# Moving one PSUM bank from the score ring to the ring of transposed scores, with banks handed over one by one

## The edit

The score buffer psS becomes a ring of three single banks in place of two pairs; the ring psT has four banks in place of three. A tile's two score banks are signalled and released one by one, so VectorE does three operations on a tile: a maximum of the far part within the first bank, the banded add with maximum, and a maximum of the whole second bank. Each tile now leaves three partial maxima. The waits count banks in place of tiles.

```diff
-    ZR, AR, PR, RR = 3, 8, 8, 3
+    ZR, AR, PR, RR, SR = 3, 8, 8, 4, 3
...
-        mm = ph.sb("mm", [P, AR, 2])
+        mm = ph.sb("mm", [P, AR, 3])
...
-        psS = ph.pb("psS", [P, 2, N])
+        psS = ph.pb("psS", [P, SR, N // 2])
...
-                    if part == 0 and u >= 2:
-
-                        pe.wait_ge(s_h, u - 1)
                     var, k0, width, at = pieces(qt)[part]
-                    ins = nc.tensor.matmul(psS[:, u % 2, at:at + width], QT[0:KR, b, hq * J + j, qt * P:(qt + 1) * P],
+                    n = 2 * u + at // 512
+                    if at % 512 == 0 and n >= SR:
+
+                        pe.wait_ge(s_h, n - SR + 1)
+                    ins = nc.tensor.matmul(psS[:, n % SR, at % 512:at % 512 + width], QT[0:KR, b, hq * J + j, qt * P:(qt + 1) * P],
                                            KT[0:KR, b, hq * 2 + var, k0:k0 + width], start=True, stop=True)
-                    if part == len(pieces(qt)) - 1:
+                    if (at + width) % 512 == 0:
                         ins.then_inc(s_s, 1)
...
-                    dve.wait_ge(s_s, u + 1)
-                    v.reduce_max(mm[:, u % AR, 1:2], psS[:, u % 2, width:N], AX)
-                    v.tensor_tensor_reduce(out=Zb[:, G % ZR, j, 0:width], in0=psS[:, u % 2, 0:width], in1=A[:, u % AR, 0:width], scale=1.0,
+                    dve.wait_ge(s_s, 2 * u + 1)
+                    v.reduce_max(mm[:, u % AR, 1:2], psS[:, 2 * u % SR, width:N // 2], AX)
+                    v.tensor_tensor_reduce(out=Zb[:, G % ZR, j, 0:width], in0=psS[:, 2 * u % SR, 0:width], in1=A[:, u % AR, 0:width], scale=1.0,
                                            scalar=-3e38, op0=ALU.add, op1=ALU.max, accum_out=mm[:, u % AR, 0:1]).then_inc(s_h, 1)
+                    dve.wait_ge(s_s, 2 * u + 2)
+                    v.reduce_max(mm[:, u % AR, 2:3], psS[:, (2 * u + 1) % SR, :], AX).then_inc(s_h, 1)
...
-                    dve.wait_ge(s_h, (G + 1) * J)
+                    dve.wait_ge(s_h, (G + 1) * J * 2)
...
-                        sp.wait_ge(s_h, u - AR + 1)
+                        sp.wait_ge(s_h, 2 * (u - AR) + 1)
```

## The computation

```python
q = q * (1.0 / hd) ** 0.5
scores = jnp.einsum('bhqd,bhkd->bhqk', q, k)
dist = jnp.clip(pos[None, :] - pos[:, None], -127, 127) + 127
scores = scores + jnp.einsum('bhqd,kqd->bhqk', q, E[dist])
attn = jax.nn.softmax(scores, axis=-1)
out = jnp.einsum('bhqk,bhkd->bhqd', attn, v)
```

## Baseline

| what | value |
|---|---|
| median of 3 runs (lowest to highest) | 1492.23 us (1483.85 to 1494.73) |
| profiled execution, its span | 1488.45 us, 1486.6 us |
| 1190 to 1260 us, inside the changed stage: PE, PEld busy | 68.89, 42.40 us of 70 |
| the same: DVE, ACT, POOL busy | 50.76, 51.77, 39.57 us of 70 |
| the same: granted TensorE clock, DMA share | 1.00, 0.65 |
| 960 to 1360 us, weight loads (PEld) waiting for ScalarE to free a ring bank: L678, L620, L642, L684 | 16.9, 14.8 + 7.4, 8.4, 5.8 us |
| the same stretch: DVE L746 waiting for PE L678; DVE L729 waiting for PE L628 | 52.1; 50.3 us |

### Profiler output for the unedited kernel

The page is one execution under the profiler, slowest core; times in us unless marked ns, Lnnn a source line. Parts: engine busy times, 40 slices in busy tenths (PEclk is TensorE's granted clock), DMA queues, the critical chain, the costliest instruction groups (busy, mean ns, idle before and its releaser), DMA issues. The chain is left out here.

```text
span 1486.6 us, 37473 instructions
## 1 busy us (share of the span) xinstructions
PE 1283.3 (86%) x14259; PEld 897.4 (60%) x14259; DVE 898.6 (60%) x2433; ACT 796.1 (54%) x1572; POOL 729.7 (49%) x1348
## 2 busy tenths in 40 slices
PE   5999999889999996217899347999999999999957
PEld 2678888748888885213677223655666566565535
DVE  5656666456666665680233265777777777767552
ACT  3556666546666563000322164777777777777643
POOL 1667767427777760017145414555655555565500
PEclk9999999999999997559899766999999999999979
DMA  7620000062000000711255358877776666666300
GB/s 222 97 43 2 2 2 2 2 131 41 3 2 2 2 2 1 268 64 55 57 112 89 65 119 242 253 226 214 225 207 195 196 191 201 191 196 189 112 1 29
DMA packets 116476, 158.02 MB, mean 106 GB/s; under 512 B 15480, under 2 KB 102392, under 8 KB 114880
## 3 DMA queue, kind: packets, MB, share of 16 engines
q1 hardware_dynamic: 109512, 150.74, 35.7%
q0 software_dynamic: 6784, 4.87, 2.4%
HBM read 87.73 MB, written 67.83 MB: 105 GB/s over the span
## 5 line engine op out<-in xcount | busy, mean ns | idle before, releaser
L354 DVE CUSTOM_DVE_ANT_0 t_Z<-t_psS,a0b_L 128x1024 f32<-128x1024 f32 x256 | 312.0, 1220 | 134.6 <-issue 116.5
L403 ACT ACTIVATE t_Pt<-t_psT 128x512 f32<-128x512 f32 x512 | 278.4, 597 | 196.6 <-PE t_psT L294 195.7
L372 POOL TENSOR_SCALAR t_Z<-t_Z,t_m 128x1024 f32<-128x1024 f32 x256 | 286.7, 1120 | 0.0
L835 ACT ACTIVATE t_Pt<-t_psT 128x512 f32<-128x512 f32 x384 | 215.6, 597 | 131.6 <-PE t_psT L655 65.6
L294 PE MATMUL t_psT<-idf,t_Z 128*128 128x128 f32 x2048 | 272.0, 277 | 0.0
L294 PEld LDWEIGHTS t_psT<-idf,t_Z 128*128 128x128 f32 x2048 | 238.9, 142 | 48.9 <-issue 10.9
L729 DVE TENSOR_REDUCE t_mm<-t_psS 128x1 f32<-128x640 f32 (+1 forms) x256 | 219.0, 856 | 76.3 <-PE t_psS L628 60.3
L628 PE MATMUL t_psS<-a1b_KT,a1b_QT 72*128 72x512 bf16 (+3 forms) x672 | 206.4, 336 | 2.3 <-DVE t_mm L730 2.2
L283 PE MATMUL t_psS<-a0b_KT,a0b_QT 72*128 72x512 bf16 x512 | 155.4, 385 | 5.5 <-PEq L78 3.3
L810 POOL TENSOR_SCALAR t_Zb<-t_Zb,t_neg 128x384 f32<-128x384 f32 (+1 forms) x256 | 138.9, 559 | 6.6
L642 PE MATMUL t_psT<-idf,t_Zb 128*128 128x128 f32 x704 | 135.5, 283 | 0.3 <-ACT t_Pt L835 0.3
(11 more groups left out here) (349 smaller groups left out, 1698.5 us busy)
## 6 DMA issues: line engine op xcount, KB each, us to landing
t_A<-relative_rows SPq DMA_DIRECT2D x192, 192.0 KB, 3.0
relative_rows<-t_rows SPq DMA_DIRECT2D x172, 192.0 KB, 2.3
relative_rows<-hT SPq DMA_DIRECT2D x84, 192.0 KB, 2.4
t_A<-relative_rows SPq DMA_DIRECT2D x64, 128.0 KB, 2.7
a1b_QT<-query_parts SPq DMA_DIRECT2D x24, 192.0 KB
x_B<-in_b SPq DMA_DIRECT2D x1, 4096.0 KB
x_A<-in_a SPq DMA_DIRECT2D x1, 4096.0 KB
a0b_QT<-query_parts SPq DMA_DIRECT2D x6, 576.0 KB
```

The costliest lines, as they stand in the source:

```text
L354: nc.vector.tensor_tensor_reduce(out=Z[:, j, :], in0=psS[:, u % 2, :], in1=L[:, qt, :], scale=1.0, scalar=3e38, op0=ALU.add, op1=ALU.min, ...
L372: nc.gpsimd.tensor_scalar(Z[:, j, :], Z[:, j, :], -1.0, m[:, j:j + 1], ALU.mult, ALU.add).then_inc(s_sub, 1)
L403: nc.scalar.activation(Pt[:, g % 2, j, half * (N // 2):(half + 1) * (N // 2)], psT[:, half_item(u, half) % RR, :], ACT.Exp).then_inc(s_exp, 1)
L835: nc.scalar.activation(Pt[q % PR], psT[:, unit_item(G, i) % RR, :], ACT.Exp).then_inc(s_exp, 1)
```

## Measured

Run time went down by 1.5%.

| | before | after |
|---|---|---|
| median, us (6 runs each, lowest to highest) | 1489.31 (1483.85 to 1494.73) | 1464.96 (1462.64 to 1470.26) |
| profiled execution, its span, us | 1488.45, 1486.6 | 1470.26, 1468.5 |

The ratio is 0.9847, 95% interval 0.9824 to 0.9869: 1.5% faster, some 23 us.

What follows compares the result with a forecast made beforehand. TensorE was taken to set the pace in the second layer's attention, losing 0.4 to 0.6 us a group to waits for ScalarE on the transposed-score ring. The sum was 1492 - 29 + 6 = 1469 us, range 1450 to 1491.

Steps and rivals of the forecast that it cites:

- the base: Whole kernel before the change: 1492 us, from which the forecast subtracts the return and to which it adds the price.
- a return by the longer ring: Second layer's attention: a fourth transposed-score bank lets TensorE run one item further ahead, returning 0.45 us per group, 29 us.
- The price of the shorter score ring: Score ring, four banks to three: may hold TensorE in groups that copy or divide outputs, 0.1 us per group, 6 us.
- VectorE's third operation: Cutting a reduction in two adds at most 0.16 us per tile, 0.6 us per group; VectorE stays behind TensorE.
- The way to the slower side: VectorE becomes the pace; shorter score ring holds TensorE 0.3 us per group beyond the gain: about 1511 us; slower by over 1%: 0.10.
- The length of a group: Second layer's attention: one group of four tiles takes about 7.60 us, 64 groups about 486 us.

## Afterwards

### Why the prediction was right

Forecast were 1469 us and a gain of 1.5%; measured were 1464.96 us and a ratio of 0.9847. Most of the 4 us between them is the base: the forecast took 1492 us from three runs, and six give 1489. The direction and the signs of the two terms, a return by the longer ring and a price of the shorter one, hold. Their sizes hold less well: 29 us were forecast as the return and 33.5 measured, 6 us as the price and 10.6 measured, both by the ratios. That the difference fits so closely, 23 us against 22.9, is in part luck: both terms were too small, and the two misses cancel.

**The main cause: TensorE no longer waits for ScalarE to free a bank of transposed scores.** The forecast said that TensorE sets the pace although it reads busy all the time, because it loses 0.4 to 0.6 us a group in waits for the ring of transposed scores, and that a fourth bank returns about 0.45 us a group, 29 us. With the rest of the change in place and the ring put back to three banks, the kernel took 1501.72 us; with four it takes 1464.96 us. The step is worth 33.5 us by the ratios to the kernel before, 31.0 us (0.49 us a group) in the stretch from the first to the last group. The waits of weight loads for ScalarE fell with it from 73.2 to 8.0 us in 400 us; in the kernel before they were 88.6 us. So the mechanism was right, and its term was a few us short.

That busy time can't show this is also the advice of the Trainium skill's page Perfetto Trace Analysis (Identifying the Most-Contended Engine): matmul busy time misjudges how close a kernel is to its limit, since matmuls are pipelined. The traces agree: 68.89 and 69.05 us of 70 are busy before and after, with 868 and 899 matmuls run. The same page's advice to rotate independent matmul groups through PSUM banks (Matmuls) is what both kernels do; here three against four banks in that rotation make the 33.5 us.

**The price of the shorter score ring** was put at 0.1 us a group, 6 us. With the old ring of transposed scores, three score banks took 1501.72 us and four took 1490.26 us: 11.5 us between the medians and 10.6 us from the first to the last group, nearly twice the term. This is the step that was mis-sized. The forecast looked for it in groups that copy or divide outputs. By the starts of the group maxima, the price lies in the groups that divide and the ones right behind them: 8.6 of 8.8 us in 56 groups. The groups that copy lost nothing. Two such waits lie in one group that divides. In the weight-load timeline after the change (start us, length us, then the idle time before and what ended it), both are of scores for a bank that VectorE's band operation frees:

```profile
1172.51 0.10 PEld L629 LDWEIGHTS t_psS<-a1b_KT,a1b_QT 72*128 72x128 bf16 x1 [0.55 <-DVE t_mm L731]
...
1173.78 0.10 PEld L629 LDWEIGHTS t_psS<-a1b_KT,a1b_QT 72*128 72x128 bf16 x1 [0.56 <-DVE t_mm L731]
```

VectorE's timeline of the same time (start us, length us) shows what came before the first: VectorE sat until TensorE had turned the maxima, and then copied and divided ahead of the tile whose score bank TensorE wanted back:

```profile
1170.94 0.23 DVE L749 COPY t_mr<-t_psT 12x128 bf16<-12x128 bf16 x1 [1.85 <-PE t_psT L679]
1171.20 0.26 DVE L762 RECIPROCAL t_rz<-t_psT 128x16 f32<-128x16 f32 x1
1171.49 0.29 DVE L766 TENSOR_TENSOR xr<-t_psT,t_rz 128x128 f32<-128x128 f32 x1
1171.70 0.28 DVE L730 TENSOR_REDUCE t_mm<-t_psS 128x1 f32<-128x128 f32 x1
1171.90 0.55 DVE L731 CUSTOM_DVE_ANT_0 t_Zb<-t_psS,t_A 128x384 f32<-128x384 f32 x1
```

The list of waits after counts 81 such waits for the band operation in 400 us, 68 of weight loads and 13 of matmuls, so they come in other groups too. But most of the waiting is where the forecast looked: of 35.5 us that TensorE waited for score banks between 956 and 1379 us, 28.6 us fall in the half of the groups that copy or divide outputs. Not all of it is lost time: with VectorE's copy of the turned maxima and the division one tile later, these waits fell from 34.1 to about 19 us in 400 us, and the stretch from the first to the last group became only 3.1 us shorter. How much the three banks cost beside the longer ring is not measured: four and four with the bank of the values' sums would be nine banks of eight.

**VectorE's third operation** was priced at up to 0.16 us a tile and said to stay behind TensorE. With four score banks and the old ring, so that only the third operation and the hand-over were new, the kernel took 1490.26 us against 1490.31: nothing. The price itself was too high, because the operations overlap. Two tiles in a row, with VectorE not idle between their first operations, start so after the change:

```profile
1172.97 0.28 DVE L730 TENSOR_REDUCE t_mm<-t_psS 128x1 f32<-128x128 f32 x1
1173.17 0.55 DVE L731 CUSTOM_DVE_ANT_0 t_Zb<-t_psS,t_A 128x384 f32<-128x384 f32 x1
...
1173.64 0.69 DVE L734 TENSOR_REDUCE t_mm<-t_psS 128x1 f32<-128x512 f32 x1
1174.25 0.28 DVE L730 TENSOR_REDUCE t_mm<-t_psS 128x1 f32<-128x128 f32 x1
```

and so before:

```profile
1164.29 0.82 DVE L729 TENSOR_REDUCE t_mm<-t_psS 128x1 f32<-128x640 f32 x1 [0.50 <-PE t_psS L628]
...
1165.51 0.82 DVE L729 TENSOR_REDUCE t_mm<-t_psS 128x1 f32<-128x640 f32 x1
```

A tile takes 1174.25 - 1172.97 = 1.28 us, against 1.22 us before: the split costs 0.06 us, where the sum of durations (0.28 + 0.69 - 0.82) suggests 0.15. The Trainium skill's page Vector Engine (DVE) Microarchitecture Reference (Measured stream behaviour on trn2, Rate slope and fixed cost) puts the fixed cost of one more instruction at about 75 ns once the queue overlaps; the trace agrees roughly, with 60 ns by the starts.

**The way to the slower side** was VectorE becoming the pace, about 1511 us. Without the far maximum of the first bank, 0.20 us less work in three quarters of the 256 tiles and 0.29 us in the others, the kernel took 1453.4 us: 12 us gained, not the 50 or more that a pace-setting VectorE would give back. So it does hold TensorE in places, but did not take over.

**The length of a group** was read as 7.60 us from one pair of groups; over all it was 7.84 us before. Groups that divide outputs are longer than the pair read, 8.5 to 8.8 us where most others take 7.6 to 7.8; every group turns maxima, and those that copy outputs are no longer than the rest.

### What to carry to other kernels

When an engine reads 98% busy with overlapping matmuls, look at the distance between starts and at who ends the waits of the weight loads: here the fourth bank took 65 us of such waits for ScalarE out of 400 us, and a stretch of 505 us became 31 us shorter. A buffer bank is worth what the ring that holds up the pace gains less what the ring that gives it up loses, and the two are measured by changing one ring at a time. Handing the buffers over in halves gained nothing by itself where TensorE did not wait for them; that it is what lets the ring be shortened cheaply was not tested.

### What the runs showed of the hardware that was not expected

VectorE's short operations overlap with their neighbours: a 128-column maximum from PSUM lasts 0.28 us but delays the next start by only 0.20 us, so splitting a reduction cost 0.06 us in place of the 0.16 us priced from the durations. And listed waits do not add up to time: with the copy of the turned maxima moved one tile later, waits of TensorE for score banks fell by about 15 us in 400 us, and the stretch from the first to the last group became 3.1 us shorter, the kernel's median 1.3 us. In the first 30 of its 63 steps, which became 0.4 us longer, VectorE waited 13.3 us for DMA to bring bias rows, where it had waited 2.1 us before the move; the other 33 steps became 3.5 us shorter.
